# Zero products between the head weights' transposes, and the first tokens as one load

**Profile.** The page is one execution under the profiler, slowest core; times in us unless marked ns, Lnnn a source line. Parts: engine busy times, 40 slices in busy tenths (PEclk is TensorE's granted clock), DMA queues, the critical chain, the costliest instruction groups (busy, mean ns, idle before and its releaser), DMA issues.

```text
span 141.9 us, 4978 instructions; the slowest of 8 cores (139.4 to 141.9 us)
## 1 busy us (share of the span) xinstructions
PE 130.1 (92%) x1665; PEld 113.2 (80%) x1665; DVE 114.3 (81%) x302; ACT 86.9 (61%) x178; POOL 64.7 (46%) x81
## 2 busy tenths in 40 slices
PE   5819999997999999899999999999999999979990
PEld 5718999996766889796899976899889788768770
DVE  5437899898899999899999999956815578877972
ACT  3206868898266556924373028996599857785950
POOL 2811489997172002450500385698952121644630
PEclk9985799999999999999999999999999999999999
DMA  2599940000000000000000000000000000010003
GB/s 84 102 266 307 288 152 6 2 0 5 5 0 5 2 0 5 5 0 2 5 0 7 5 0 5 0 5 0 0 5 2 0 2 0 5 37 2 5 0 111
DMA packets 3913, 5.07 MB, mean 36 GB/s; under 512 B 429, under 2 KB 2738, under 8 KB 3890
## 3 DMA queue, kind: packets, MB, share of 16 engines
q1 hardware_dynamic: 3746, 4.72, 11.5%
q10 hardware_dynamic: 144, 0.04, 0.1%
HBM read 4.24 MB, written 0.52 MB: 34 GB/s over the span
## 4 chain that ended last, share of the span: by engine, by line
PE 84%; DMA 5%; issue 3%; DVE 3%; SPq 1%; ACT 1%; DVEq 0%; ACTq 0%
PE banks L687 15%; PE banks L725 11%; PE banks L704 7%; PE banks L670 6%; PE banks L671 5%; PE banks L715 5%; PE banks L672 5%; PE banks L746 5%; DMA hid<-in_heads_kq 5%; PE banks L755 5%; PE banks L599 3%; PE banks L608 2%; PE banks L854 2%; PE banks L620 2%; PE banks L863 1%
## 5 line engine op out<-in xcount | busy, mean ns | idle before, releaser
L429 POOL TENSOR_TENSOR prob<-prob,b_mx 128x1024 f32<-128x1024 f32 x7 | 13.4, 1908 | 19.5 <-DVE b_mx L1267 19.4
L1015 ACT ACTIVATE vbuf<-banks 128x512 f32<-128x512 f32 x15 | 8.8, 595 | 16.4 <-PE banks L687 16.2
L1007 ACT ACTIVATE kbuf<-banks 128x512 f32<-128x512 f32 x18 | 10.8, 598 | 7.6 <-PE banks L672 6.9
L725 PE MATMUL banks<-vbuf,probT 128*64 128x128 f32 x256 | 15.3, 274 | 0.1
L725 PEld LDWEIGHTS banks<-vbuf,probT 128*64 128x64 f32 x256 | 14.1, 137 | 1.0 <-issue 0.7
L687 PE MATMUL banks<-vfc_hi,vn_hi 128*64 128x512 f16 x64 | 13.2, 379 | 0.0
L687 PE MATMUL banks<-vfc_lo,vn_hi 128*64 128x512 f16 x64 | 13.2, 379 | 0.0
L687 PE MATMUL banks<-vfc_hi,vn_lo 128*64 128x512 f16 x64 | 13.2, 379 | 0.0
L1260 DVE SCALAR_TENSOR_TENSOR prob<-banks,cols 128x512 f32<-128x512 f32 x16 | 10.6, 684 | 1.9 <-PE banks L704 1.9
L1245 DVE COPY vbuf<-banks 128x512 f32<-128x512 f32 x17 | 11.1, 676 | 0.3 <-PE banks L687 0.3
L704 PE MATMUL banks<-kbuf 64*64 64x64 f32 x512 | 9.9, 222 | 1.3 <-issue 1.3
(11 more groups left out here) (186 smaller groups left out, 381.1 us busy)
## 6 DMA issues: line engine op xcount, KB each, us to landing
hid<-in_heads_kq SPq DMA_DIRECT2D x4, 256.0 KB, 7.8
hid<-in_heads_vf SPq DMA_DIRECT2D x2, 512.0 KB, 9.8
xcs<-in_xc SPq DMA_DIRECT2D x3, 256.0 KB, 10.2
rows<-in_rows SPq DMA_DIRECT2D x1, 512.0 KB, 11.8
ffn<-in_ffn SPq DMA_DIRECT2D x1, 512.0 KB, 13.2
out<-hid SPq DMA_DIRECT2D x4, 128.0 KB, 2.1
xcs<-in_xc SPq DMA_DIRECT2D x2, 128.0 KB, 5.2
cols<-in_cols ACTq DMA_DIRECT2D x1, 43.0 KB, 3.3
```

Of the source, the lines that this page charges most:

```text
L429: engine.tensor_tensor(prob[:, t % PROBS], prob[:, t % PROBS], b_mx[:, t, :].unsqueeze(2).to_broadcast((P, H, SEQ)), ALU.subtract).then_in ...
L725: last = mm(half(to, par)[:, 0:D], probT[:, t % 2, hp, par * SEQ:(par + 1) * SEQ], vbuf[:, (2 * t + par) % VRING, hp, :], start=(hp == 0), ...
L1007: activation(kbuf[:, g % 2, hp], from_.rearrange("p (a t) -> p a t", a=2), ACT.Copy).then_inc(k_evac_act, 1)
```

**Starting point.**

- time, median of 3 runs (lowest to highest): 142.11 us (141.76 to 142.37)
- profiled execution: 143.46 us
- span of its slowest core (core 1): 141.9 us
- spans of cores 0, 2, 3, 4, 5: 141.4, 139.8, 141.3, 140.4, 139.4 us
- first matmul of `keys(0, 0)` (L670) on cores 0, 2, 3, 4, 5: 18.66, 17.97, 18.59, 18.06, 17.92 us
- TensorE busy, core 1: 130.1 us (92%)
- start of the statistics of group 0, context and tokens, core 1: 4.27 and 9.31 us

**Reference program.**

```python
B, T, D, H, HS = 128, 64, 128, 16, 64
qn, kn, vn = ln(x), ln(ctx), ln(ctx)                 # layer norm, gain, shift
qh, kh, vh = (einsum('btd,hed->bhte', a, W) for a, W in ((qn, Wq), (kn, Wk), (vn, Wv)))
attn = einsum('bhte,bhse->bhts', qh, kh) + rel_bias[idx]
p = softmax(attn / 8)
out = einsum('bhts,bhse->bhte', p, vh).reshape(B, T, H * HS)
x1 = x + out @ fc_w.T + fc_b
x2 = x1 + gelu(ln(x1) @ W1.T + b1) @ W2.T + b2
f, c = ln(x2), ln(ctx)
cross = gelu(softmax(f c^T / sqrt(D)) c @ fc1.T + fc1_b) @ fc2.T + fc2_b
n = ln(cross)
y = f + gamma2 * (cross + gamma1 * softmax(n n^T / sqrt(D)) n)
```

**Patch.** The tokens and the context of group 0 become one load with one semaphore, ahead of the first head load. Zero products are put ahead of every one of the first seven transposes, 18 in all, and the run ahead of `project_ctx(0)` grows from 5 to 7. That makes 20 more products, or 40 more matmuls of 128x124. Nothing else moves.

```diff
-        ctx_loaded = [x_loaded[g] if g else sem("ctx_loaded0") for g in range(G)]
+        ctx_loaded = x_loaded
...
-            sp.dma_start(xcs[:, 0, 1], xc[0][:, 1]).then_inc(ctx_loaded[0], 16)
+            load_xc(0)
             load_kq(0)
-            sp.dma_start(xcs[:, 0, 0], xc[0][:, 0]).then_inc(x_loaded[0], 16)
             load_kq(1)
...
-            warm_up(); transpose_heads(0, None); transpose_heads(1, None); transpose_heads(2, None)
-            transpose_ctx(0, None); transpose_heads(3, None); transpose_x(0, None); keep_warm(5, XF_AT[0], None)
+            warm_up(); keep_warm(4, HEADS_AT[0], None); transpose_heads(0, None); keep_warm(4, HEADS_AT[1], None)
+            transpose_heads(1, None); keep_warm(3, HEADS_AT[2], None); transpose_heads(2, None)
+            keep_warm(2, CTX_AT[0], None); transpose_ctx(0, None); keep_warm(2, HEADS_AT[3], None)
+            transpose_heads(3, None); keep_warm(3, X_AT[0], None); transpose_x(0, None); keep_warm(7, XF_AT[0], None)
             project_ctx(0, None); prep_v(0, None, heads_out(0)); transpose_x(1, heads_out(1))
```

**After the run.** The kernel now needs 0.88% less time.

| | before | after |
|---|---|---|
| time, median of 13 runs each | 142.52 us (141.76 to 144.08) | 141.38 us (140.76 to 141.92) |
| ratio after / before, 95% interval | | 0.9912 (0.9887 to 0.9938) |
| profiled execution | 143.46 us | 141.4 us |
| span of the slowest core | 141.9 us (core 1) | 139.9 us (core 5) |
| first matmul of `keys(0, 0)`, eight cores | 17.71 to 19.09 us, mean 18.26 | 16.78 to 17.88 us, mean 17.11 |

The kernel is faster by 0.9%, about 1.25 us. The times of `keys(0, 0)` are from the eight cores' timelines of the one profiled execution.

What follows compares the result with a forecast made beforehand. The prediction took TensorE, nearly always busy from keys(0, 0) on, as the bound. With keys(0, 0) 0.5 to 0.9 us earlier, 142.1 less about 0.9, with a little more from later stalls, gave 141.2 us, range 140.0 to 142.5 us.

Steps and rivals of the forecast that it cites:

- The start decides the end: From keys(0, 0) on TensorE is nearly always busy, so what its start gains reaches the end at least one for one.
- The clock holds through a shorter wait: In the 3.68 us wait for head loads, sixteen zero matmuls fill some 1.7 us; the rest should leave the clock up.
- The clock's worth: Before keys(0, 0): full speed saves 0.43 us per four transposes, 1 us on ten zero matmuls; 24 added cost 2.5 us.
- The merged load: In the load queue, one issue of about 0.47 us goes, so later loads land up to that much earlier.
- The value weights end the way: On core 0 their second load ends TensorE's wait at 17.57 us; keys(0, 0) starts near 18.3 us on the slowest core.
- The other side: Remaining wait still halves the clock; added zero matmuls cost 0.2 us each, keys(0, 0) starts after 19.5 us, total 142.9 us.

**Why the prediction was right.**

The main cause of the gain is that one load fewer is issued ahead of the second head load. The merged load alone, with the zero products as before, moved the mean span of a core from 139.90 to 138.81 us (time 0.9929 of before), the whole change moved it to 138.91 us, and the zero products alone to 139.81 us (time 0.9990 of before, interval across 1). With one load of only 8 KB added ahead of the second head load of the changed kernel the mean span was at 139.86 us again, and the slowest core, which the time goes by, had lost 0.88 of its gain of 1.33 us. What the zero products add on top is not settled. With the load alone the clock still fell on seven of eight cores in the profiled execution, and two of them started `keys(0, 0)` at 19.38 and 19.81 us and ended at 142.1 and 142.5 us; with the zero products too no core of 13 executions took over 140.4 us.

The forecast of 141.2 us, between 140.0 and 142.5, held the 141.38 us measured, and the 0.9 us it took off stand beside 1.25 us by the ratio. That the two times lie so close is in part luck: the load was priced at half of what it brought, the clock at more than it brought, and the forecast started from 142.1 us, where 13 runs gave 142.5.

- **The start decides the end.** Said: what `keys(0, 0)` gains reaches the end at least one for one. Right. On all eight cores the span was that start plus 121.5 to 122.9 us before and 121.1 to 122.0 us after, while the mean start moved from 18.26 to 17.11 us. In these two executions the mean span moved by 0.7 us more than the start, which no run explains; over the other executions too the mean span of a core moved by 0.99 us (139.90 to 138.91).
- **The clock holds through a shorter wait.** Said: eight zero matmuls ahead of each of the first two head loads fill 1.7 us of the wait of 3.68 us, and the rest is near a length that a core had stood at full speed (1.25 us). The clock held, but the reason was weak. The rest, 2.0 us, is longer than the 1.66 us after which the same core ran at half speed, and in the changed kernel no core waited for the second head load at all. The four transposes of the second head load took 0.60 us on all eight cores, against 1.09 us before on the slowest, and those of the first, after waits of up to 1.28 us, 0.60 to 0.63 us. With the two loads kept and the zeros added they took 0.63 us even after 1.40 us of waiting on one core and 2.12 us on another, so the length of the wait alone does not decide; what else does stays open. The Trainium skill, in "TensorE: Matmul & The Clock Gate", section "Wait — 56ns, not 53.3ns?", has the gap between matmuls of 128 columns about twice as long on the cold clock as on the warm one; the 0.207 and 0.108 us of a zero matmul here agree.
- **The clock's worth.** Said: 20 transposes and ten zero matmuls run twice as fast, 24 zero matmuls are added, and TensorE comes to the value weights about 1 us earlier. This step failed in its size, and 16 transposes ran at half speed on that way, not 20. On core 1 TensorE came to the value weights 1.99 us earlier (14.55 in place of 16.54 us), but 1.40 of it were there when the second head transposes began. The way from the second head transposes to `keys(0, 0)` shrank from 9.00 to 8.41 us, by 0.59 us, which is what the clock brought less its price. On that way 24 zero matmuls were added, which at 0.108 us each took 2.6 us; the ten that were there cost 1.0 us less (2.07 to 1.08), and the rest of the way gave 2.2 us (6.93 to 4.73), 0.24 of it a wait. With the zeros alone the mean span shows 0.09 us of it. Without the zeros behind the second head load the wait for the value weights took their place (0.72 and 1.22 us on one core), and the ratio was 0.9898, not distinguishable from the 0.9912 of the change.
- **The merged load.** Said: it takes one issue of 0.47 us out of the queue, and later loads land up to that much earlier. This step failed, and it is the main one. The load alone moved the mean span by 1.09 us, about twice the issue. In the changed kernel the cores had 1300 KB by 8 us in place of 927, and the DMA engines no longer stood at a share of 0.19 between 4 and 6 us (core 1; 0.83 after). The way from there to the end shows in the changed kernel with the 8 KB load added: the transposes of the third head load started 0.94 us later on average, and `keys(0, 0)` 0.95 us later.
- **The value weights end the way.** Said: their second load, at 17.57 us on one core, keeps `keys(0, 0)` at 18.3 us on the slowest core. Wrong, and it follows from the term above. The loads moved by more than the issue, in the profiled execution no core of the changed kernel waited for the value weights, and the latest `keys(0, 0)` was at 17.88 us.
- **The other side.** The case that the wait still halves the clock while the added products cost 0.2 us each (142.9 us) did not come.

How an issue of half a us came to move the start of `keys(0, 0)` by about 1 us is not settled. The 8 KB load shows that it is not a matter of bytes: it shifted the next issue by 0.53 us and the mean span by 0.95 us, and with it the DMA engines were at a share of 0.58 in the sixth us against 0.91 without it. Nor is it the order of the tokens alone, as that load left the order as it was. The Trainium skill, in "DMA: Bandwidth & Descriptors", section "Rules for kernel authors", advises to join many small transfers into one, since under 64 KB overhead is most of the cost; the 8 KB load agrees, while the two halves joined here were 128 KB each and their joining paid as well.

**What to carry to other kernels.**

In a burst of loads that the start of a kernel waits for, count the loads ahead of the one that is wanted, not only their bytes: one more, even of 8 KB, cost each core about 1 us here, twice its issue. Look at the DMA share in windows of 1 to 2 us over the first stretch; a hole there (0.19 of the engines' time here) may be a gain to be had, and the waits of the engines show it only as "waiting for the load". Work that keeps the clock up costs what it takes at full speed, and on a stretch without waits that can eat nearly the whole gain of the clock (0.09 us left of it here, with the zero products alone). Where the metric is the slowest core, look at the late cores too and not only at the mean: with the load alone, two cores whose clock had fallen in a wait started their main work 2.6 and 3.0 us behind the mean of the other six.

**What the runs showed beside this.**

The clock in the records and the speed of the matmuls do not always agree. On core 3 of the kernel before, the granted clock is 1.00 from 8 to 10 us, and four transposes in that window take 1.09 us, the half-speed figure (the timeline, then the window):

```profile
8.53 1.09 PE L608 MATMUL banks<-ident,hid 128*128 128x128 f32 x4 [2.59 <-DMA hid<-in_heads_kq]
```

```profile
8.00:10.00 2.00, 1.09 (x4) 0.72 (x4) 0.73 (x4) 0.29 (x1) 0.00 (x0) 1.00 1.08 382
```

The mean granted clock of that core is 0.996, and still its span is 141.3 us. Here the duration of a known matmul told more than the record.
